# Self attention of a transformer megakernel: units ordered by query tile instead of by head group

**Profiler page.** The page is one execution under the profiler, slowest core; times in us unless marked ns, Lnnn a source line. Parts: engine busy times, 40 slices in busy tenths (PEclk is TensorE's granted clock), DMA queues, the critical chain, the costliest instruction groups (busy, mean ns, idle before and its releaser), DMA issues. The chain is left out here.

```text
span 733.9 us, 16138 instructions; the slowest of 8 cores (723.2 to 733.9 us)
## 1 busy us (share of the span) xinstructions
PE 569.8 (78%) x6632; PEld 347.2 (47%) x6656; DVE 502.6 (68%) x841; ACT 427.7 (58%) x777; POOL 105.0 (14%) x305
## 2 busy tenths in 40 slices
PE   4588489999897888999899863387577757588996
PEld 3345234565654534655654521245354434355665
DVE  2572386776257387687246459999999995898154
ACT  3254237768534427778544454687768677676444
POOL 5062003451013000420002000000000000000010
PEclk9999889999999999999998985588967888888999
DMA  8148910241019010530026040000000000000000
GB/s 243 64 105 79 187 83 2 36 69 36 15 25 230 3 46 2 77 62 3 2 38 98 2 189 0 1 1 1 1 1 1 1 1 1 2 1 2 2 0 8
DMA packets 18235, 31.58 MB, mean 43 GB/s; under 512 B 2348, under 2 KB 14194, under 8 KB 17522
## 3 DMA queue, kind: packets, MB, share of 16 engines
q1 hardware_dynamic: 16212, 29.71, 18.8%
q10 hardware_dynamic: 1950, 0.83, 0.5%
HBM read 23.03 MB, written 7.51 MB: 42 GB/s over the span
## 5 line engine op out<-in xcount | busy, mean ns | idle before, releaser
L1842 DVE TENSOR_REDUCE mpart<-ring 128x1 f32<-128x400 f32 (+1 forms) x256 | 130.2, 568 | 37.1 <-PE ring L1570 36.1
L1750 ACT ACTIVATE prob<-x_ps 128x1024 f32<-128x1024 f32 (+1 forms) x112 | 102.7, 965 | 9.2 <-PE x_ps L1649 8.5
L2595 ACT ACTIVATE prob<-xa_ps 128x512 f32<-128x512 f32 (+2 forms) x107 | 61.9, 598 | 31.2 <-PE xa_ps L2223 22.2
L2506 ACT ACTIVATE un<-s_sb 128x1601 fp8e4<-128x1601 f32 x31 | 47.7, 1538 | 42.9 <-DVE s_sb L2875 42.2
L2219 PE MATMUL xa_ps<-neg_id,un 128*128 128x128 bf16 (+1 forms) x364 | 42.9, 252 | 37.5 <-ACT prob L2595 37.5
L1570 PE MATMUL ring<-k_st,q_st 64*128 64x400 bf16 (+1 forms) x256 | 58.9, 342 | 13.9 <-DMA k_st<-kc_dram 6.9
L1664 PE MATMUL av_ps<-prob,va 128*9 128x128 f32 (+1 forms) x1664 | 66.5, 274 | 0.4 <-ACT o_sb L1755 0.3
L2083 PE MATMUL ring<-k_st,q_st 128*128 128x400 bf16 (+1 forms) x128 | 43.0, 412 | 24.2 <-ACT s_sb L2516 19.4
L2866 DVE MAX8 mpart<-s_sb 128x8 f32<-128x1601 f32 x32 | 56.8, 1817 | 5.2 <-ACT s_sb L2516 5.2
L2516 ACT ACTIVATE s_sb<-ring 128x400 f32<-128x400 f32 (+1 forms) x128 | 58.9, 527 | 1.4 <-PE ring L2083 0.4
L2875 DVE MATCH_REPLACE8 s_sb<-m8b,s_sb 128x1601 f32<-128x1601 f32 x32 | 57.7, 1813 | 0.0
(11 more groups left out here) (451 smaller groups left out, 982.0 us busy)
## 6 DMA issues: line engine op xcount, KB each, us to landing
k_st<-kc_dram SPq DMA_DIRECT2D x24, 300.2 KB, 10.0
kc_dram<-k SPq DMA_DIRECT2D x9, 300.0 KB, 6.0
ctx_t<-in_ctxT SPq DMA_DIRECT2D x3, 800.5 KB, 6.0
w<-in_w SPq DMA_DIRECT2D x1, 2048.0 KB, 10.4
w<-in_w SPq DMA_DIRECT2D x1, 1856.0 KB, 16.3
kc_dram<-k SPq DMA_DIRECT2D x9, 200.0 KB, 6.8
w<-in_w SPq DMA_DIRECT2D x1, 1664.0 KB, 6.3
table<-in_rope SPq DMA_DIRECT2D x1, 1601.0 KB, 13.7
```

The costliest lines, as they stand in the source:

```text
L1750: nc.scalar.activation(prob[0:size, k % NPROB, :, 0:w], x_ps[0:size, 2 * (k % 2):2 * (k % 2) + 2, 0:w], ACT.Exp, scale=HEAD_SCALE).then_in ...
L1842: nc.vector.tensor_reduce(mpart[:, n % 4, 2 * hf + pl, c:c + 1], ring_ps[:, plan.at["s", n, i] % BANKS, 0:chunks[c][1]], AX.X, ALU.max).th ...
L2595: nc.scalar.activation(prob[0:size, s % NPROB, 0:w], x_ps[0:size, s % XBANKS, 0:w], ACT.Exp, scale=HEAD_SCALE).then_inc(g["exp"].sem, 1)
```

**Timings so far.**

| what | before |
|---|---|
| median of 3 runs | 735.03 us |
| the profiled execution's own time | 735.65 us |
| its span, slowest of 8 cores | 733.9 us |
| PE busy | 569.8 us (78%) |
| VectorE busy | 502.6 us (68%) |
| ScalarE busy | 427.7 us (58%) |
| GpSimd busy | 105.0 us (14%) |
| row maxima of self attention, L1410, x48 | 30.9 us busy, 686 ns each |

**Task.**

```python
qkv = x_norm @ W_qkv + b_qkv
q, k, v = jnp.split(qkv, 3, axis=-1)
q = q.reshape(B, N, NH, hd).transpose(0, 2, 1, 3)
k = k.reshape(B, N, NH, hd).transpose(0, 2, 1, 3)
v = v.reshape(B, N, NH, hd).transpose(0, 2, 1, 3)
attn_w = jax.nn.softmax(jnp.einsum('bhqd,bhkd->bhqk', q, k) * scale, axis=-1)
attn_out = jnp.einsum('bhqk,bhkd->bqhd', attn_w, v)
...
attn_out = attn_out @ W_proj + b_proj
x = x + gate_a[:, None] * attn_out
```

**Change tried.** The units are numbered by query tile first: unit 0 to 3 are the four head groups of the first query tile, unit 4 to 7 those of the second. So all four groups' keys and queries are placed in the prologue and behind unit 0. The combination of the first query tile stands behind unit 5 in the loop. In the first layer one of the four value projections moves from behind unit 5 to behind unit 3, and one from behind unit 5 to behind unit 4.

```diff
-        self.prologue = [("kp", 0), ("qp", 0)] + pair(0) + [("kp", 1)] + pair(1) + [("qp", 1), ("m", 0)] + pair(2) + [("kp", 2)]
+        self.prologue = [("kp", 0), ("qp", 0)] + pair(0) + [("kp", 1), ("qp", 1)] + pair(1) + [("m", 0), ("kp", 2), ("qp", 2)] + pair(2)
         self.before = {n: [("m", n + 1)] for n in range(1, NU - 1)}
         self.after = {n: pair(n + 3) for n in range(NU - 3)}
-        self.after[0].insert(0, ("m", 1))
+        self.after[0] = [("m", 1), ("kp", 3), ("qp", 3)] + self.after[0]
         self.last = {n: [] for n in range(NU)}
-        self.last[0], self.last[1], self.last[2] = [("qp", 2)], [("kp", 3)], [("qp", 3)]
-        self.last[NU - 2], self.last[NU - 1] = [("c", 0)], [("c", 1)]
+        self.last[NG + 1], self.last[NU - 1] = [("c", 0)], [("c", 1)]
         if ahead:
             for k in range(Opening.AHEAD, 4):
                 self.last[k - 1].insert(0, ("k", k))
             for k in range(4):
-                self.last[(4, 5, 5, 6)[k]].insert(0, ("v", k))
+                self.last[(3, 4, 5, 6)[k]].insert(0, ("v", k))
...
-                t, qt = divmod(n, NQT)
+                qt, t = divmod(n, NG)
...
-                pe.wait_ge(g["ocopy"].sem, g["ocopy"].at(NQT * (upto - 1) + qt + 1))
+                pe.wait_ge(g["ocopy"].sem, g["ocopy"].at(NG * qt + upto))
...
                 elif item[0] == "v":
                     v_proj(r, item[1])
+                elif item == ("c", 0):
+                    combine(0, 0, NG)
...
                 for item in plan.last[n]:
                     ring_item(item)
-            combine(0, 0, NG - 1)
             combine(1, 0, NG - 1)
-            combine(0, NG - 1, NG)
             values(NU - 1)
             combine(1, NG - 1, NG)
```

More of the change, by code:

```diff
@@ L1213, in values @@
             def values(n):
-                t = n // NQT
+                t = n % NG
                 pe.wait_ge(g["exp"].sem, g["exp"].at(n + 1))
@@ L1277, in max_out @@
             def max_out(item):
-                t, qt = divmod(item[1], NQT)
+                qt, t = divmod(item[1], NG)
                 arrived(item)
```

**Effect.** Run time went up by 1.0%.

| | before | after |
|---|---|---|
| median, runs of the first comparison | 734.69 us (4 runs) | 741.62 us (4 runs, 740.93 to 743.72) |
| ratio, 95% interval | 1 | 1.0105 [1.0079, 1.0131] |
| profiled execution's own time | 735.65 us | 743.72 us |
| its span, slowest core | 733.9 us | 741.9 us |

A forecast was written before the change was run, and what follows sets the result against it. Self-attention was taken as bound by TensorE's order of work and short chains to VectorE, ScalarE and GpSimd. Terms: -0.6 + 1.6 + 1.0 = +2.0 us, less 1 us for loop gaps, giving 736.0 us, range 731 to 740.

The forecast's parts named there:

- gaps in the loop: Self-attention loop: the moved selection matmuls may fill TensorE's gaps, so 1 us was taken off the sum.
- 0.5 us of exposed copy in each of two groups: Groups 2 and 3: scores wait for the query copy right ahead; 0.8 us a stage, 1.6 us for stages two and three.
- The first stage's keys: First stage: unit 2's maxima and GpSimd's key splits come 2 us later, delaying cross attention's keys; half counted, 1 us.
- The tail: Stage end: 12 of 28 selection matmuls stay there, 1.45 instead of 3.39 us, so 1.9 us shorter in each stage.
- net 0.2 us gained per stage: Each self-attention stage: tail 1.9 us shorter, loop about 1.7 us longer; 0.6 us gained in all three.
- The loop's term: Behind unit 5: the 16 moved matmuls meet only 0.21 us of TensorE idling, so the loop grows by about 1.7 us.
- The strongest way to end faster: All three stages: the loop hides the 16 matmuls altogether, 5.7 us gained, and front loading costs nothing: 729.3 us.

**Why the prediction was wrong.**

It said 736.0 us, 731 to 740; the kernel takes 741.6 us, 1.05% more than before. The direction was right and the size was not: 1.0 us of loss was forecast, about 7.7 us was measured. Two terms made most of the miss. The first stage was down for 1.0 us, and with the change in that stage alone the kernel lost 3.8 us; the second and third were down for 1.2 us (1.6 for copies, less 0.4 gained at the tail), and with the change in those two alone it lost 4.4 us. Another 1 us was taken off for gaps in the loop.

**The main cause.** With the units ordered by query tile, units 1, 2 and 3 each need the queries of a group not used before, and each is scored right behind that group's placement. In the third stage TensorE waits 0.51, 0.51 and 0.83 us there for the copies, and unit 2 is scored 3.7 us later (12.13 us from the stage's first placement instead of 8.40). That the order costs most, and not the early placing, was shown by keeping the old order with the same early placements. Unit 2 is then still late, at 11.07 us, but unit 5 of the third stage comes at 24.71 us at full clock, against 24.17 before and 26.18 in the new order, and the kernel takes 1.0019 [1.0002, 1.0036] of the time before. The new order with the same placements, and the combination at the end in both, takes 1.0075 [1.0053, 1.0097]. The difference is 4.1 us; besides the order the two kernels differ only in the places of two value projections in the first stage. Other TensorE work put between placements and scores brought the changed kernel from 1.0105 back to 1.0050 [1.0028, 1.0072].

**The step that failed: "I estimate 0.5 us of exposed copy in each of two groups, 0.8 us a stage after what the lighter loop takes back, 1.6 us for stages two and three."** The size of one exposed copy was right (0.51 us). But three are exposed and not two, as unit 1 needs a new group too, the third costs 0.83 us, the loop took back too little, and the clock was not in it. With the change in those two stages alone the kernel is 0.60% [0.20, 1.01] slower, 4.4 us. In the third stage 2.0 us remain at unit 5 at full clock. On top of that TensorE falls to 1.2 GHz for 3.4 or 6.8 us there, on all 8 cores instead of one, which costs 0.75 or 1.5 us; with the early placements in the old order 6 of 8 cores show it. In the second stage all 8 cores have 3.4 us of half clock instead of two, and half of that stage's 2.0 us of loss arises behind its last selection matmul, where it falls on five of them.

**The first stage's keys: "I count half, 1 us".** That step failed as well: the path was right, the halving was not. An estimated 2 us of delay was 2.9 us: unit 2's maxima leave GpSimd at 13.41 us instead of 10.50, and the last key split ends 2.9 us late. With the old order and the same early placements it ends 1.9 us late, so the order adds 1 us here. Sharing a busy DMA queue hid none of it: TensorE idles as long ahead of the first scores of cross attention (median of the cores 4.9 us, 3.95 before). The changed first stage alone costs 0.52% [0.30, 0.74], 3.8 us.

**The tail: "the tail shortens by 1.9 us", the loop grows by 1.7 us, "net 0.2 us gained per stage".** The loop's term was right: unit 5 to 6 grew from 1.91 to 3.61 us in the third stage. The tail returned only 1.01 us (5.96 to 4.95 us from unit 7's second scores to the last selection matmul). Before, the 28 matmuls covered unit 7's exponential and the copy of unit 6's sums behind it; the 12 that are left need that copy first, wait 0.70 us and take 1.60 instead of 1.45 us. A net gain of 0.2 us was a loss of 0.7 us in the second and third stage, 1.4 us in all by the traces. With the first query tile's combination put back behind the loop the two stages are 3.0 us shorter, as the second also loses its half-clock stretch on six cores; the times with and without this part are too close to tell.

**"less 1 us for gaps in the loop that the moved selections may fill"** had no row behind it, and the loop grew by the full 1.70 us of the moved selections, so none of it showed.

**The strongest way to end faster**, a loop that hides the 16 matmuls and front loading for nothing, did not occur: no self-attention stage got shorter.

What stays open: how the 2.0 us of the third stage at unit 5 divide between the work moved ahead and the waits that follow on it. Hiding the copies gave back 1.2 us of it. What decides on which cores the clock falls is open too.

**What to carry to other kernels.**

Numbering units so that each of the first ones needs new operands puts the copy behind each preparation on the path; an order that uses each prepared operand twice in a row hides it under the second use. Before work is moved out of a tail, ask what it hides there: 1.9 us of matmuls returned 1.0 us, as the rest had to wait for an exponential they had covered. Where a slack engine feeds a transfer, follow the delay of its first input to the last transfer: GpSimd was busy 14% of the span, and 2.9 us of delay passed through it whole.

**What the runs showed of the hardware.**

- TensorE's clock fell while the engine was at work. Without the fillers, TensorE was busy for 5.98 us in the first 8.2 us of the first stage, and six of 8 cores then ran at half clock for 13.7 or 17.1 us; two with the same work kept the full clock. With the fillers it was busy for 7.16 to 7.40 us there and no core fell, not even behind the next 8.2 us with 5.97 or 5.98 us busy. In the third stage cores with equal work differed: in the run with the combination behind the loop two cores kept the full clock up to unit 5 and six did not. What decides between them was not settled.
- Taking out filler matmuls whose output nobody reads made the kernel 2.0% slower than before, about 7 us slower than the changed kernel that has them.
- The time at which the keys are back varies more than the 2.9 us by which the change delays them: in the profile of before the first cross attention's scores start between 52.31 and 57.68 us from the first placement on the 8 cores, though the last key split ends on all of them between 26.07 and 26.12 us.
